# The expert stage, with its chunks pipelined over double buffers and the router's logits made with experts on partitions

**Trace summary.** One profiled execution on the slowest core, in us unless ns is written; L12 is line 12 of the kernel. 1 busy time (PEld: TensorE's weight loads), 2 busy tenths in 40 slices (PEclk: granted clock), 3 DMA queues, 4 the chain that ended last, 5 costly groups with the idle time before them and its releaser, 6 DMA issues. The chain is left out here.

```text
span 3833.4 us, 57106 instructions
## 1 busy us (share of the span) xinstructions
PE 3345.7 (87%) x18410; PEld 1691.7 (44%) x18410; DVE 2789.3 (73%) x4210; ACT 2244.8 (59%) x3984; POOL 955.0 (25%) x906
## 2 busy tenths in 40 slices
PE   7849999886989897988769999999999999996896
PEld 3327777674555555767322222222222222223664
DVE  6639999995555563544568888888888888844665
ACT  5759999995010101212116888888888888882342
POOL 7539999993000000000220000000000000001100
PEclk9969999998999998999878999999999999997998
DMA  3448333402010102020330010000001000001101
GB/s 127 167 143 191 101 99 100 120 25 89 27 52 27 52 11 57 12 63 12 110 86 7 13 25 20 15 20 14 21 13 25 14 21 13 13 4 59 33 22 44
DMA packets 187734, 197.94 MB, mean 52 GB/s; under 512 B 66962, under 2 KB 134162, under 8 KB 186708
## 3 DMA queue, kind: packets, MB, share of 16 engines
q1 hardware_dynamic: 187492, 194.79, 17.9%
HBM read 127.38 MB, written 67.37 MB: 51 GB/s over the span
## 5 line engine op out<-in xcount | busy, mean ns | idle before, releaser
L1677 DVE TENSOR_REDUCE attn_part_max<-attn_pM 128x1 f32<-128x1024 f32 x1024 | 1204.9, 1219 | 161.4 <-PE attn_pM L1732 158.1
L1657 ACT ACTIVATE attn_probs<-attn_pE 128x512 f32<-128x512 f32 x2048 | 1089.7, 597 | 204.9 <-PE attn_pE L1781 201.0
L1781 PE MATMUL attn_pE<-attn_q,attn_k_exp 128*128 128x512 bf16 x2048 | 628.6, 385 | 31.0 <-ACT attn_q L1629 24.7
L535 POOL TENSOR_TENSOR scan_dbu<-scan_du,scan_b_all 128x2048 f32<-128x2048 f32 x128 | 578.3, 4554 | 16.9 <-DVE scan_h L594 15.0
L1752 PE MATMUL attn_pA<-attn_probs,attn_v 128*32 128x512 f32 x4096 | 560.3, 604 | 0.0
L594 DVE TENSOR_TENSOR_SCAN scan_h<-scan_abar,scan_states,scan_dbu 128x512 f32<-128x512 f32 x384 | 458.9, 1282 | 0.5 <-ACT scan_abar L559 0.5
L1781 PEld LDWEIGHTS attn_pE<-attn_q,attn_k_exp 128*128 128x128 bf16 x2048 | 139.3, 97 | 607.3 <-ACT attn_probs L1657 456.7
L559 ACT ACTIVATE scan_abar<-scan_delta,scan_decay 128x512 f32<-128x512 f32 x512 | 377.5, 738 | 16.4 <-DVE scan_h L594 16.3
L608 PE MATMUL scan_hT<-scan_ident,scan_h 128*128 128x128 f32 x2048 | 323.8, 282 | 69.8 <-ACT scan_hcT L546 28.1
L546 ACT ACTIVATE scan_hcT<-scan_hT,scan_c_t 128x512 f32<-128x512 f32 x512 | 372.5, 728 | 2.2 <-PE scan_hT L608 2.0
L946 PE MATMUL moe_pP<-moe_w_qkv,moe_xT 128*128 128x384 f32 x1024 | 355.1, 508 | 10.6 <-DVE moe_acc L836 10.6
(11 more groups left out here) (274 smaller groups left out, 3870.8 us busy)
## 6 DMA issues: line engine op xcount, KB each, us to landing
scan_b_all<-mid_BC SPq DMA_DIRECT2D x32, 1024.0 KB, 10.0
attn_q<-mid_q_parts SPq DMA_DIRECT2D x224, 64.0 KB, 2.4
mid_gT<-front_gT SPq DMA_DIRECT2D x8, 1024.0 KB, 8.0
mid_uT<-front_uT SPq DMA_DIRECT2D x8, 1024.0 KB, 9.4
mid_dT<-front_dT SPq DMA_DIRECT2D x8, 1024.0 KB, 4.3
scan_delta<-mid_dT SPq DMA_DIRECT2D x8, 1024.0 KB, 7.5
scan_u_in<-mid_uT SPq DMA_DIRECT2D x8, 1024.0 KB, 9.8
scan_g<-mid_gT SPq DMA_DIRECT2D x8, 1024.0 KB, 5.4
```

What stands on the lines that cost most here:

```text
L535: nc.gpsimd.tensor_tensor(dbu[:, G % NDBU, :, :], du[:, u % 2, :, :], b_row, ALU.mult).then_inc(dbu_ready, 1)
L1657: nc.scalar.activation(probs[:, kt % 4, h, :], pE[:, bank(item), :], ACT.Exp, scale=SCALE).then_inc(exp_done, 1)
L1677: nc.vector.reduce_max(part_max[:, h, j, i:i + 1], pM[:, m % 2, :], AXIS_X).then_inc(max_read, 1)
L1781: nc.tensor.matmul(pE[:, bank(item), :], k_exp[:, par, kt * 128:(kt + 1) * 128], q[:, qc, h, :], start=True, stop=True).then_inc(e_psum, 1)
```

**Timings so far.**

| what | us |
|---|---|
| median time | 3829.44 |
| the profiled execution | 3835.25 |
| its span | 3833.4 |
| TensorE busy over the span | 3345.7 (87%) |
| first load of the expert stage issued | 919.41 |
| first product of the stage | 962.9 |
| last product of the stage begins | 1446.2 |

**Task.**

```python
logits = _normalize(flat, -1) @ _normalize(sim_matrix, 0) - jax.nn.sigmoid(gates)   # 16 experts
gated = jax.nn.relu(logits)
mask = _ste(gated)                       # where none is active: the two largest logits
...
rw = jax.nn.softmax(masked_logits, axis=-1)
q = jnp.einsum('bte,bted->btd', rw, jnp.einsum('btc,ecd->bted', hidden_states, q_proj))
k = jnp.einsum('bte,bted->btd', rw, jnp.einsum('btc,ecd->bted', hidden_states, k_proj))
v = jnp.einsum('bte,bted->btd', rw, jnp.einsum('btc,ecd->bted', hidden_states, v_proj))
```

**Patch.** The loops over chunks are written out. xT, rw and mixed get two buffers, taken in turn by chunk. The next chunk's head, logits and gate are cut into parts that stand between the products and mixes of the current chunk, and the turn of q and k of a chunk stands in the next one. The logits are made with sim as the stationary operand, 16 experts on partitions and 512 tokens in the free dimension, copied by ScalarE and turned back by four transposes. The loads at the start are reordered, and each has a semaphore of its own kind.

```diff
-        xT = s.sb("xT", [128, KD, CH])
+        xT = s.sb("xT", [128, 2, KD, CH])
+        rw = s.sb("rw", [128, 2, TPC, NE])
-        mixed = s.sb("mixed", [128, TPC, QKV])
+        mixed = s.sb("mixed", [128, 2, TPC, QKV])
+        lgT = s.sb("lgT", [NE, CH])
...
+        ROUTE, SPLIT = 1, 4
...
+                sp.dma_start(sim[:], a["sim"].rearrange("(k p) n -> p k n", p=128)).then_inc(sim_in, 16)
                 sp.dma_start(yT[:], yT_view[:, :, 0:CH]).then_inc(y_in, 16)
+                sp.dma_start(w_out[:], a["W_out"].rearrange("(m p) n -> p m n", p=128)).then_inc(w_in, 16)
                 sp.dma_start(xr[:], xr_view[:, 0:TPC, :]).then_inc(y_in, 16)
+                sp.dma_start(ident[:], a["ident"]).then_inc(ident_in, 16)
+                sp.dma_start(gate_sig[:], a["gates"].broadcast_to([128, NE])).then_inc(aux_in, 16)
+                sp.dma_start(expert_no[:], a["expert_no"]).then_inc(aux_in, 16)
+                for k in range(KD):
+                    sp.dma_start(w_qkv[:, k, :], a["w_qkv"][k * 128:(k + 1) * 128, :]).then_inc(qkv_in, 16)
...
+                for c in range(NCH):
+                    more = c + 1 < NCH
+                    mix(c, 0, 0, NE)
+                    if more:
+                        add_x(c + 1, 0)
+                    mix(c, 1, 0, NE)
+                    if more:
+                        add_x(c + 1, 2)
+                        statistics(c + 1)
+                    mix(c, 2, 0, 4)
+                    if more:
+                        normalize(c + 1)
+                    mix(c, 2, 4, NE)
+                    if more:
+                        clamp(c + 1)
+                    mix(c, 3, 0, 2 * SPLIT)
+                    if more:
+                        gate_a(c + 1)
+                    mix(c, 3, 2 * SPLIT, NE)
+                    if more:
+                        gate_b(c + 1)
...
+                def move_logits(c):
+                    act.wait_ge(lgT_psum, c + 1)
+                    at_least(act, lg_psum, c)
+                    nc.scalar.activation(lgT[:], pX[0:NE, :], ACT.Copy).then_inc(lgT_ready, 1)
...
+                for c in range(NCH):
+                    if c:
+                        move_qk(c - 1)
+                    if c + 1 < NCH:
+                        squares(c + 1)
+                        move_in(c + 1)
+                        move_logits(c + 1)
+                        exponent(c + 1)
...
                 def logits(c):
                     pe.wait_ge(xT_ready, (c + 1) * KD)
                     pe.wait_ge(x1_ready, (c + 1) * TPC)
+                    for k in range(KD):
+                        last = nc.tensor.matmul(pX[0:NE, :], sim[:, k, :], xT[:, c % 2, k, :], start=(k == 0), stop=(k == KD - 1))
+                    last.then_inc(lgT_psum, 1)
+
+                def turn_logits(c):
+                    pe.wait_ge(lgT_ready, c + 1)
                     for j in range(TPC):
+                        last = nc.tensor.transpose(pX[:, j * NE:(j + 1) * NE], lgT[:, j * 128:(j + 1) * 128], ident[0:NE, 0:NE])
+                    last.then_inc(lg_psum, 1)
+
+                def products(c, j, p0, p1):
+                    for pr in range(p0, p1):
+                        n = c * BANKS + j * PAIRS + pr
+                        at_least(pe, acc_step, 2 * (n - NP + 1))
                         for k in range(KD):
-                            last = nc.tensor.matmul(pX[:, j * NE:(j + 1) * NE], xT[:, k, j * 128:(j + 1) * 128], sim[:, k, :], start=(k == 0), stop=(k == KD - 1))
-                    last.then_inc(lg_psum, 1)
...
+                for c in range(NCH):
+                    more = c + 1 < NCH
+                    products(c, 0, 0, PAIRS)
+                    if more:
+                        head_x(c + 1, 0)
+                    if c:
+                        turn_qk(c - 1)
+                    products(c, 1, 0, PAIRS)
+                    if more:
+                        head_x(c + 1, 2)
+                    products(c, 2, 0, PAIRS)
+                    if more:
+                        head_t(c + 1)
+                    products(c, 3, 0, ROUTE)
+                    if more:
+                        logits(c + 1)
+                    products(c, 3, ROUTE, SPLIT)
+                    if more:
+                        turn_logits(c + 1)
+                    products(c, 3, SPLIT, PAIRS)
+                turn_qk(NCH - 1)
```

More of the change, by code:

```diff
@@ L669, in expert_front @@
         ssq, ssq_clamped, inv_norm = s.sb("ssq", [128, TPC]), s.sb("ssq_clamped", [128, TPC]), s.sb("inv_norm", [128, TPC])
-        xT = s.sb("xT", [128, KD, CH])
-        logit, gated, active, shifted, expd, rw = (s.sb(n, [128, TPC, NE]) for n in ("logit", "gated", "active", "shifted", "expd", "rw"))
+        xT = s.sb("xT", [128, 2, KD, CH])
+        rw = s.sb("rw", [128, 2, TPC, NE])
+        logit, gated, active, shifted, expd = (s.sb(n, [128, TPC, NE]) for n in ("logit", "gated", "active", "shifted", "expd"))
         top, top_idx, top_f = s.sb("top", [128, TPC, 8]), s.sb("top_idx", [128, TPC, 8], mybir.dt.uint32), s.sb("top_f", [128, TPC, 8])
@@ L683, in expert_front @@
         pQK = s.ps("pQK", [128, CH])
[L685 to L692, removed]
+        sim_in, y_in, w_in, ident_in, aux_in, qkv_in = (s.sem(n) for n in ("sim_in", "y_in", "w_in", "ident_in", "aux_in", "qkv_in"))
+        x1_out, qk_out = s.sem("x1_out"), s.sem("qk_out")
+        rw_out, v_out = ([s.sem(f"{n}_{par}") for par in ("even", "odd")] for n in ("rw_out", "v_out"))
+        const_set, simsq_ready, sim_psum, eps_ready, pow_sim, sim_ready, sig_ready = (s.sem(n) for n in (
+            "const_set", "simsq_ready", "sim_psum", "eps_ready", "pow_sim", "sim_ready", "sig_ready"))
+        x1_psum, x1_ready, ln_step, var_ready, rstd_ready, xh_ready, norm_ready, ssq_ready, inv_ready = (s.sem(n) for n in (
+            "x1_psum", "x1_ready", "ln_step", "var_ready", "rstd_ready", "xh_ready", "norm_ready", "ssq_ready", "inv_ready"))
+        lgT_psum, lgT_ready = s.sem("lgT_psum"), s.sem("lgT_ready")
+        xT_psum, xT_ready, lg_psum, lg_read, gate_step, shift_ready, exp_ready, rw_ready = (s.sem(n) for n in (
+            "xT_psum", "xT_ready", "lg_psum", "lg_read", "gate_step", "shift_ready", "exp_ready", "rw_ready"))
+        p_psum, acc_step, mix_ready, qk_psum, qk_ready = (s.sem(n) for n in ("p_psum", "acc_step", "mix_ready", "qk_psum", "qk_ready"))
         yT_view = a["yT"].rearrange("(m p) t -> p m t", p=128)
@@ L697, in expert_front @@
         BANKS = TPC * PAIRS
-        NW = 7
+        ROUTE, SPLIT = 1, 4
+        LN_STEPS = TPC + 6
+        GATE_A = 3 + 2 * TPC
+        GATE = GATE_A + 7 + 2 * TPC
         with nc.Block() as block:
@@ L702, in _, with load_y @@
             def _(sp):
[L703 to L707, removed]
+                def load_y(c):
+                    sp.dma_start(yT[:], yT_view[:, :, c * CH:(c + 1) * CH]).then_inc(y_in, 16)
+                    sp.dma_start(xr[:], xr_view[:, c * TPC:(c + 1) * TPC, :]).then_inc(y_in, 16)
@@ new lines, in store_x1, with store_rw, store_v @@
+                def store_x1(c):
+                    sp.wait_ge(x1_ready, (c + 1) * TPC)
+                    sp.dma_start(x1_view[:, c * TPC:(c + 1) * TPC, :], x1[:]).then_inc(x1_out, 16)
+                def store_rw(c):
+                    sp.wait_ge(rw_ready, c + 1)
+                    sp.dma_start(rw_view[:, c * TPC:(c + 1) * TPC, :], rw[:, c % 2, :, :]).then_inc(rw_out[c % 2], 16)
+                def store_v(c):
+                    sp.wait_ge(mix_ready, (c + 1) * TPC)
+                    sp.dma_start(v_view[:, c * TPC:(c + 1) * TPC, :], mixed[:, c % 2, :, 2 * HD:QKV]).then_inc(v_out[c % 2], 16)
@@ L708, in _, with store_qk @@
+                def store_qk(c):
+                    sp.wait_ge(qk_ready, c + 1)
+                    sp.dma_start(a["qkT"][:, c * CH:(c + 1) * CH], qkT[:]).then_inc(qk_out, 16)
+                sp.dma_start(sim[:], a["sim"].rearrange("(k p) n -> p k n", p=128)).then_inc(sim_in, 16)
                 sp.dma_start(yT[:], yT_view[:, :, 0:CH]).then_inc(y_in, 16)
+                sp.dma_start(w_out[:], a["W_out"].rearrange("(m p) n -> p m n", p=128)).then_inc(w_in, 16)
                 sp.dma_start(xr[:], xr_view[:, 0:TPC, :]).then_inc(y_in, 16)
[L711 to L718, removed]
@@ L721, in qkv_stores @@
[L721 to L735, removed]
@@ new lines, in _ @@
+                sp.dma_start(gate_sig[:], a["gates"].broadcast_to([128, NE])).then_inc(aux_in, 16)
+                sp.dma_start(expert_no[:], a["expert_no"]).then_inc(aux_in, 16)
+                for k in range(KD):
+                    sp.dma_start(w_qkv[:, k, :], a["w_qkv"][k * 128:(k + 1) * 128, :]).then_inc(qkv_in, 16)
+                store_x1(0)
+                load_y(1)
+                store_rw(0)
+                for c in range(NCH):
+                    if c:
+                        store_qk(c - 1)
+                    if c + 1 < NCH:
+                        store_x1(c + 1)
+                    if c + 2 < NCH:
```

(262 more changed lines are left out.)

9 lines of the change are left out of this document (removed).

**Effect.** Run time went down by 2.3%.

The changed kernel takes 3744.39 us (median of 4, 3742.17 to 3747.88) against 3833.6 us for the kernel before (median of 4, 3829.14 to 3839.49). The ratio is 0.9767, with a 95% interval of 0.9748 to 0.9786.

The account below looks back on a forecast made before the run. TensorE was taken to set the expert stage's pace. Waits 47 us, logits 6 and start 10 sum to 63 us; with a little more from fewer breaks, 3764 us was forecast, range 3746 to 3784.

Parts of the forecast that it names:

- the waits: In the expert stage, TensorE's waits for xT's copy, first scaling, mixed tile and x1: 51.8 us in all, 47 counted.
- The way to slower: In each chunk, VectorE frees banks late; gate's 7 us plus transposed route's 3 stall TensorE: 80 us against 63; slower 0.02.
- the start: At the expert stage's start, loading sim, yT and W_out first starts the first projection near 927, not 938.3: 10 us.
- the clock: TensorE's products in the expert stage, priced at four records of 0.35 us each, 32 products about 45 us per chunk.
- fewer breaks in TensorE's work: In the expert stage, a little more gain beyond the sum of 63 us, giving 3764 us.
- the logits: Router logits in each chunk: old form 3.5 us, turned form 2.8 us, giving 6 us over eight chunks.
- the wait for the first scaling: In front of each chunk, TensorE waits 1.5 us for the first scaling behind the gate; products would hide it.

**Why the gain was larger than forecast.**

**The main cause of the gain:** TensorE's breaks between chunks are gone, and they cost twice. Their own length came to 45.3 of the 87.3 us between the profiled spans: from the stage's first product to its last, TensorE was idle for 47.0 us before and 1.7 after. Behind each chunk's end the granted clock also fell from 1.00 to 0.50, the lower of the two levels (1.2 GHz instead of 2.4), and the next logits and first products ran at that. TensorE's busy time in this stretch fell by another 27.2 us, most of it by this. In the kernel before, with those breaks filled by useless products and nothing else changed, the clock stayed at 1.00 and the same products and logits were busy 14.9 and 10.6 us less. In the changed kernel, with one break of 4.6 us per chunk put back, the products were busy 13.9 us more. The start of the stage gave another 10.7 us, and 4.1 us lie in the unchanged stages ahead and behind. The Trainium skill, "TensorE: Matmul & The Clock Gate", Part 1, says of this clock that "the default state is throttled, and activity releases the throttle"; this case's trace agrees, with 0.50 behind a chunk's breaks, 1.00 again after some work (from about 1031.5, where work had begun at 1022.3), and 1.00 throughout where TensorE was kept at work.

**Right: the waits.** The forecast read four waits of TensorE (for the copy of xT, the first scaling, the mixed tile and x1), 51.8 us in all, and counted on 47 us of them. Between the first and the last product they came to 46.9 us, and 1.6 us are left. There the pipeline hides the copy of xT, the mixed tile and x1 fully, and the gate up to 0.2 us a chunk. The way to slower that the forecast named, VectorE freeing the banks late with the gate between the mixes, cost these 0.2 us a chunk and not 10.

**Right: the start.** 10 us were forecast from loading sim, yT and W_out first, and 10.7 were measured. The parts were a little off: the first projection came 9.8 us earlier behind the first load, not 11, and from there to the first product it took 0.9 us less (24.6 to 23.7), where the forecast had 1 us more.

**Wrong, and the step that failed: the clock.** The forecast gave "fewer breaks in TensorE's work" about 2 us beyond its sum of 63. It priced a product by the mean of a stretch, four records of 0.35 us, as if this were its cost. The mean mixes two speeds: 32 records took 10.49 us in the middle of a chunk (0.33 each), and the first ones behind a break about twice as long (four records in 2 us at 0.50, eight at 1.00). What the half clock cost was some 25 us: with the breaks filled, the products were busy 14.9 us less and the logits 10.6. In the changed kernel TensorE's busy time between the first and the last product fell by 27.2 us (13.6 in the products, 7.5 in the logits, the rest in small groups and where groups meet), of which the forecast had 8 (2 for this term, 6 for the logits). These 19 us are most of the 24 us by which the gain exceeded the forecast. That the time fell below the range, and not just inside it, is partly chance: it did so by 1.6 us, and the scan stage ahead, which the change leaves alone, ended 3.1 us earlier in the trace.

**Wrong in its reason: the logits.** The forecast set 3.5 us a chunk for the old form against 2.8 for the turned one and counted 6 us; the traces show 7.5 us less for the group, near enough, but by luck. The old form's 3.5 us were at the half clock. With the pipeline alone and the old logits kept, they took 1.96 us a chunk, against 1.89 and 0.42 for the turned form, and a chunk was 0.6 us shorter. In the product stretch the saving belongs to the pipeline, and the turned form gives a little of it back. The full time with the old logits was 3749.8 us, 5.4 us longer; in the two traces the stages that are the same in both kernels took 6.7 us more, for a reason that no run shows, so what the form does to the full time stays open.

**Wrong in its reading: the wait for the first scaling.** The forecast put its 1.5 us a chunk down to the gate. In the trace of the kernel before it stands in the middle of the chunk, where VectorE comes from adding and normalizing the next chunk's x1, with the granted clock at 1.00:

```profile
1064.34 5.43 PE L946 MATMUL moe_pP<-moe_w_qkv,moe_xT 128*128 128x384 f32 x16 [1.51 <-DVE moe_acc L836]
```

The gate itself was not waited for, because the four products beside it ran at the half clock; once they ran at the full one, with the breaks filled, it was waited for as well, and this wait doubled from 10.6 to 21.6 us. In the changed kernel both are hidden up to 0.2 us a chunk, so the sum was right by the row and wrong by the reason.

**What to carry to other kernels.**

Before pricing TensorE's busy time, split it by the granted clock: if the same shape shows two durations at two clocks, look at the break in front of the slow ones; here closing it earned its length and the difference. A break can be tested by filling it with work that is thrown away; if its stage gets faster, the break cost more than its length. Read this in the stage itself, as the unchanged stages moved by up to 13 us between the kernels here. And a cheaper form of an operation should be compared with the old one at the clock it will run at, and not at the clock of the place that it leaves.

**What the runs showed of the hardware.**

- In the records the fall comes late: with a wait of 4.6 us per chunk put back into the changed kernel, the clock stood at 1.00 in the last 2.3 us of one such idle stretch, and at 0.50 from about the time that work began again, at 1010.3, until about 1014. In the kernel before it fell just ahead of the work in one chunk (0.90 from 1020 to 1022) and just behind its start in the next.
- Not every break had this price. Waits of 1.5 and 0.85 us with products around them left the clock at 1.00 in the kernel before; its break of 1.3 us and the one of 3.25 us, with only 0.66 us of transposes between, were followed by 9.2 us at 0.50 in one chunk (1022.3 to 1031.5) and by less in the next (about 1086.5 to 1093).
- The old logits, sixteen records of 16 columns that each load 128 columns of weights, took 1.95 us at the full clock and up to 3.59 at the half one, and their weight loads follow that clock too: a load took 333 ns in the kernel before and 192 ns with the breaks filled (medians).
